# Expert pieces of a two-layer mixture-of-experts block issued in twos, on eight cores

**Profile.** One profiled execution on the slowest core, in us unless ns is written; L12 is line 12 of the kernel. 1 busy time (PEld: TensorE's weight loads), 2 busy tenths in 40 slices (PEclk: granted clock), 3 DMA queues, 4 the chain that ended last, 5 costly groups with the idle time before them and its releaser, 6 DMA issues. The chain is left out here.

```text
span 432.6 us, 8872 instructions; the slowest of 8 cores (419.6 to 432.6 us)
## 1 busy us (share of the span) xinstructions
PE 396.7 (92%) x3392; PEld 304.7 (70%) x3392; DVE 287.0 (66%) x862; ACT 216.3 (50%) x390; POOL 155.4 (36%) x182
## 2 busy tenths in 40 slices
PE   1799999999988999979999999999989989998974
PEld 0667774546677776547778888788878878887862
DVE  3546894243665884254778888878877877986741
ACT  1554224435651225741333756765665775666642
POOL 4400001001224100022425676665657665556430
PEclk9999997559995999998999999999999999999986
DMA  7993000000000000000000000000000000000000
GB/s 169 384 341 118 2 0 2 2 1 2 2 0 0 2 1 2 2 2 0 2 2 2 2 2 2 0 2 3 2 2 2 2 0 2 2 2 14 14 10 15
DMA packets 3770, 12.01 MB, mean 28 GB/s; under 512 B 272, under 2 KB 2576, under 8 KB 3472
## 3 DMA queue, kind: packets, MB, share of 16 engines
q1 hardware_dynamic: 3728, 11.44, 8.1%
HBM read 10.92 MB, written 0.52 MB: 26 GB/s over the span
## 5 line engine op out<-in xcount | busy, mean ns | idle before, releaser
L552 PE MATMUL ps<-s_ffn,hf 128*128 128x128 f32 x544 | 74.4, 282 | 4.5 <-DVE acc L1299 3.2
L552 PEld LDWEIGHTS ps<-s_ffn,hf 128*128 128x128 f32 x544 | 68.9, 196 | 11.4 <-issue 8.8
L1108 POOL TENSOR_TENSOR ln_v<-mv,s_start 128x2 f32<-128x2 f32 x40 | 7.8, 196 | 176.3 <-DVE mv L1224 175.3
L1155 POOL TENSOR_TENSOR rr<-rv,s_start 128x16 f32<-128x16 f32 x16 | 46.3, 2895 | 42.7 <-DVE rv L1479 42.7
L544 PE MATMUL ps<-xnT_high,up_high 128*128 128x512 f32 x88 | 47.8, 544 | 0.6 <-DVE acc L1299 0.6
L1464 DVE TENSOR_TENSOR Pr<-ps,s_attn 128x512 f32<-128x512 f32 x64 | 39.7, 683 | 8.3 <-PE ps L797 8.2
L915 ACT ACTIVATE hf<-ps 128x512 f32<-128x512 f32 x32 | 19.0, 599 | 47.9 <-PE ps L546 47.9
L935 ACT ACTIVATE Pr<-ps 128x768 f32<-128x768 f32 x32 | 25.6, 811 | 33.7 <-PE ps L636 33.4
L1035 ACT ACT_TABLE_LOAD x31 | 39.8, 1283 | 0.6
L546 PE MATMUL ps<-xnT_high,low_ffn 128*128 128x512 f32 x88 | 35.8, 406 | 0.0
L545 PE MATMUL ps<-xnT_low,up_high 128*128 128x512 f32 x88 | 35.7, 405 | 0.0
(11 more groups left out here) (147 smaller groups left out, 848.8 us busy)
## 6 DMA issues: line engine op xcount, KB each, us to landing
s_attn<-w_attn SPq DMA_DIRECT2D x1, 3402.0 KB, 20.7
s_ffn<-w_ffn SPq DMA_DIRECT2D x1, 2944.0 KB, 28.6
s_ffn<-w_ffn SPq DMA_DIRECT2D x2, 768.0 KB, 10.2
s_attn<-w_attn SPq DMA_DIRECT2D x1, 580.5 KB, 8.0
s_late<-w_late SPq DMA_DIRECT2D x1, 528.0 KB, 11.0
x_in<-x SPq DMA_DIRECT2D x2, 256.0 KB, 9.7
s_ffn<-w_ffn SPq DMA_DIRECT2D x2, 256.0 KB, 6.8
out<-R SPq DMA_DIRECT2D x4, 128.0 KB, 2.1
```

What stands on the lines that cost most here:

```text
L552: last = mm(dst[:, i * P:(i + 1) * P], lhs[j][:, k * P:(k + 1) * P], rhs_blocks[j], start=(j == 0), stop=(j == n - 1))
L1155: G.tensor_tensor(rr[:, :], rv[:, :], W["minus_half"][:, :], ALU.pow).then_inc(var_root, 1)
```

**Old kernel.**

| what | value |
|---|---|
| median of 3 runs | 431.37 us (428.05 to 431.77) |
| profiled execution: its own time / span of its slowest core | 434.38 us / 432.6 us |
| spans of the 8 cores | 419.6 to 432.6 us |
| mean granted TensorE clock, slowest core / the others | 0.939 / 0.966 to 0.979 |
| TensorE matmul (PE) busy | 396.7 us, 92% |
| TensorE weight load (PEld) busy | 304.7 us, 70% |
| VectorE (DVE) busy | 287.0 us, 66% |
| ScalarE (ACT) busy | 216.3 us, 50% |
| GpSimd (POOL) busy | 155.4 us, 36% |
| PE busy, 240 to 400 us | 155.4 of 160 us |

**Reference program.**

```
xn = layernorm(x)                                   # x: 32 x 256 x 128, f32
x  = x + attention0(xn)                             # 16 heads of 8, causal, ALiBi bias, softmax
       + experts0(xn)                               # 8 experts 128 -> 256 -> 128, silu, two chosen per token, 4 zero experts
xn = layernorm(x)
x  = x + retention(xn)                              # 4 layers in sequence: retention (8 heads of 16) and a gelu FFN
       + experts1(xn)                               # 8 experts + 1 shared: silu(x Wg) * (x Wu) (192 wide), then W_down
# for e in experts:  out += comb[:, e] * ( hidden(x, e) @ W_down[e] )
```

**Modification.** The two orders of pieces are regrouped. Before: first product, second product, first product, second product. After: both first products of a block, then both second products of an earlier expert. In the second part a count of PLAN now stands for two pieces, so a slot takes 0, 2 or 4 of them, and the counts are new: from step 3 to step 16, slots 0, 2 and 4 are empty, slots 1 and 5 take one pair, slot 3 one pair or none. VectorE gets one more wait ahead of add_experts.

```diff
--- before.py
+++ after.py
@@ -114,7 +114,7 @@
 
     order = [("up0", p, 0, 0), ("up0", p, 0, 1)]
     for e in range(1, E0):
-        order += [("up0", p, e, 0), ("down0", p, e - 1, 0), ("up0", p, e, 1), ("down0", p, e - 1, 1)]
+        order += [("up0", p, e, 0), ("up0", p, e, 1), ("down0", p, e - 1, 0), ("down0", p, e - 1, 1)]
     return order + [("down0", p, E0 - 1, b) for b in range(NB)]
 
 
@@ -129,8 +129,7 @@
             order += couple(0, 0) + couple(1, 2)
         order += couple(3 * pair + 2, 6 * pair + 4)
         for odd in range(2):
-            hidden = couple(3 * pair + 3 + odd, 6 * pair + 6 + 2 * odd)
-            order += [hidden[0], ("down", p, 2 * pair + odd, 0), hidden[1], ("down", p, 2 * pair + odd, 1)]
+            order += couple(3 * pair + 3 + odd, 6 * pair + 6 + 2 * odd) + [("down", p, 2 * pair + odd, b) for b in range(NB)]
     return order + [("down", p, E1, b) for b in range(NB)]
 
 
@@ -213,25 +212,25 @@
     (0, 5): [("in2", 3)], (1, 0): [("in3", 3), ("turn1", 3)], (1, 2): [("logits1", 1)], (1, 5): [("weights1", 1)],
 }
 PLAN = [
-    2, 1, 1, 1, 2, 2,
-    1, 1, 1, 1, 1, 1,
-    1, 1, 1, 1, 1, 1,
-    1, 1, 0, 1, 1, 1,
-    1, 1, 0, 1, 1, 1,
-    1, 1, 0, 1, 1, 1,
-    1, 1, 0, 1, 0, 1,
-    1, 1, 0, 1, 1, 1,
-    1, 1, 0, 1, 1, 1,
-    1, 1, 0, 1, 0, 1,
-    1, 1, 0, 1, 1, 1,
-    1, 1, 0, 1, 1, 1,
-    1, 1, 0, 1, 0, 1,
-    1, 1, 0, 1, 1, 1,
-    1, 1, 0, 1, 1, 1,
-    1, 1, 0, 1, 0, 1,
-    1, 1, 1, 1, 1, 1,
-    1, 1, 1, 0, 0, 0,
-    1, 0, 0, 0, 0, 0,
+    1, 1, 0, 1, 1, 0,
+    1, 1, 0, 1, 0, 0,
+    1, 0, 1, 0, 1, 0,
+    0, 1, 0, 1, 0, 1,
+    0, 1, 0, 0, 0, 1,
+    0, 1, 0, 0, 0, 1,
+    0, 1, 0, 1, 0, 1,
+    0, 1, 0, 0, 0, 1,
+    0, 1, 0, 1, 0, 1,
+    0, 1, 0, 0, 0, 1,
+    0, 1, 0, 0, 0, 1,
+    0, 1, 0, 1, 0, 1,
+    0, 1, 0, 0, 0, 1,
+    0, 1, 0, 1, 0, 1,
+    0, 1, 0, 0, 0, 1,
+    0, 1, 0, 0, 0, 1,
+    0, 1, 0, 1, 0, 1,
+    1, 1, 0, 0, 0, 0,
+    0, 0, 0, 0, 0, 0,
 ]
 
 
@@ -240,8 +239,8 @@
     out = {}
     for i, n in enumerate(PLAN):
         h, s = divmod(i, SLOTS)
-        out[h, s] = LAST.get((h, s), []) + queue[:n]
-        queue = queue[n:]
+        out[h, s] = LAST.get((h, s), []) + queue[:2 * n]
+        queue = queue[2 * n:]
     assert not queue
     return out
 
@@ -1506,6 +1505,7 @@
             def add_ffn(m):
                 c = m % 4
                 if m >= HALVES - 4:
+                    dve.wait_ge(mid_ready, m + 1)
                     add_experts(c)
                 dve.wait_ge(w2_ps, m + 1)
                 V.tensor_tensor(flat(R[:, two(c)]), flat(R[:, two(c)]), bank[5][:, 0:T], ALU.add).then_inc(ffn_added, 1)
```

**Estimate beforehand.** The prediction took TensorE to bound the kernel where the change acts. It summed 431.4 - 3 (adjacent first products) + 10.5 (slot 0) + 4 (slot 4) = 442.9 and took 442 us, range 431 to 451.

**Outcome.** The kernel now needs 5.8% more time.

The changed kernel took 455.80 us in the median of 4 runs (453.56 to 457.07), the kernel before 431.57 us beside it. The ratio is 1.0585, 95% interval 1.0497 to 1.0672: 24.2 us slower. Which clock a core is granted differs from one execution to the next, and the core that is granted least sets the time, so a median can move by some us where cores at the same clock do not differ.

What follows compares the result with a forecast made beforehand.

Steps and rivals of the forecast that it cites:

- Slower, since TensorE bounds the pipeline and any wait in its order lengthens the span: From 240 to 400 us TensorE is busy 155.4 of 160 us, so added waits lengthen the span; slower by over 1%: 0.75.
- About 3 us gained by first products that come right behind one another, and next to nothing in the opening: Some 28 couples become adjacent, first matmul 0.23 us instead of 0.34: about 3 us less; next to nothing in the opening.
- 10.5 us for TensorE's wait for the copy of Osb with slot 0 empty: Before the transposes of Osb, steps 3 to 16: TensorE stands some 0.75 us, 14 times, about 10.5 us more.
- 4 us for the wait of the output projection for Zt: Slot 4 empty: about eight more waits for Zt, 0.77 us each before, some shortened by slot 3's pair: 4 us.
- The number of pieces doesn't change, so nothing else pays this back: Whole kernel: with the same number of pieces, nothing else was expected to make up for the added waits; no size given.
- The order and the pairing were taken as free: Pieces' new order and pairs: the forecast named no cost for them, only about 3 us less from adjacent first products.
- The rival, a better clock that brings 426 us: Slowest core's clock rises from 0.939 and ScalarE and VectorE run ahead: about 426 us; faster by over 1%: 0.13.

**Why the prediction was wrong.**

The main cause of the measured outcome, 455.8 us for 431.6, is that the new slot counts leave empty the slots whose pieces covered waits in TensorE's order. A piece is one product of an expert, and a slot is a place between two stages of the pipeline where pieces run; in the changed kernel a slot takes no piece or two, never four. With the new order and the old slot counts the kernel took 427.7 us (0.991 of before); with the old order of the second block's pieces and the new slot counts it took 455.9 us. The slots that were emptied cost 23.8 us of the stretch from the first to the last copy of Osb (the retention's result, copied by ScalarE), and slot 3, where it holds a gate and its up together, another 4.7.

- **Slower, since TensorE bounds the pipeline and any wait in its order lengthens the span: right.** TensorE's busy time stayed (394.5 us for 396.7), and the pipeline's stretch from the first to the last copy of Osb grew from 189.1 to 215.4 us. The Trainium skill's "PSUM — Partial Sum Buffer", section "Engine vs sequencer instructions", has the rule behind it: matmuls start and complete in program order, so no later piece slips in front of a waiting one. The trace agrees: the last eight matmuls of the retention (L810) and the transposes of Osb started 1.12 us apart in 14 steps, and the next pieces, further back in the order, did not run in between.
- **About 3 us gained by first products that come right behind one another, and next to nothing in the opening: the size was right, the reason only in part, and the opening was not nothing.** The pieces' matmuls cost 2.9 us less in the stretch, with one piece more in it. A first product's first matmul takes 0.32 us to the next start behind another kind and 0.23 us behind its like, 23 times in the stretch: 2.1 us. But with the second block's old order and the new slot counts, where only 9 first products follow another, the pieces cost the same within 0.3 us. What gains is two pieces in one slot, of whichever kind. With the new order and the old slot counts the stretch gained nothing (189.0 us), and the opening, up to the first copy, was 3.9 us shorter on cores with like clocks; 1.9 of them match a wait of TensorE for VectorE's sum over the first block's experts, which fell from 3.2 to 1.3 us.
- **10.5 us for TensorE's wait for the copy of Osb with slot 0 empty: right.** The distance behind the last retention products went from 0.33 to 1.12 us, 14 times, in all 11.4 us.
- **4 us for the wait of the output projection for Zt, ScalarE's copy of its input, with slot 4 empty: near.** It was 5.4 us: with slot 4 empty the eight matmuls before the projection take 1.5 to 1.8 us to the next start, with a piece behind them mostly 0.8 to 0.9.
- **"The number of pieces doesn't change, so nothing else pays this back", and nothing else costs: this step failed.** The sum priced slots 0 and 4 and put slot 3 at nothing, save as cover for Zt. But slot 3 was emptied in 8 steps. There TensorE goes from the hidden product straight to the scores, which need VectorE's rotation and ScalarE's copy of the gates, Gs (4.0 us more), and is sooner at the product that needs gelu's result (3.0 us more). With one of slot 1's two pieces put into slot 3 in these steps (and a piece into slot 0) the two fell to 0.6 and 0. Another 4.7 us come from waits for xh (3.4) and xm (1.3), VectorE's normalised values. These 11.7 us were missing from the sum: 11.5 us over before were forecast, 24.2 measured.
- **The order and the pairing were taken as free: they cost where slot 3 holds a gate and its up.** VectorE then stands until silu is done, and all its later work is late. In the changed kernel, on a core with a clock of 0.978, timeline of all engines (start us, duration us, engine, line, operation, tiles, shape, count, and in brackets the idle time before and its releaser):

```profile
302.81 0.20 ACT L1034 ACTIVATE fetched<-s_start 128x1 f32<-128x1 f32 x1
302.92 0.58 ACT L962 ACTIVATE th<-ps 128x512 f32<-128x512 f32 x1
...
303.54 0.69 DVE L1377 TENSOR_TENSOR hf<-th,ps 128x512 f32<-128x512 f32 x1 [3.93 <-ACT th L962]
...
304.14 2.48 DVE L1463 TENSOR_TENSOR Pr<-ps,s_attn 128x512 f32<-128x512 f32 x4
...
308.92 0.60 DVE L1228 TENSOR_SCALAR xh<-R,mv,ln_r 128x128 f32<-128x128 f32 x2
...
309.58 0.44 PE L539 MATMUL ps<-s_start,xh 128*128 128x128 f32 x2 [0.67 <-DVE xh L1228]
```

  The silu waits behind gelu and a table load on ScalarE; VectorE stands 3.93 us, then its causal products, sums and xh follow, and TensorE stands 0.67 us for xh. In the changed kernel four steps have a gate and its up in slot 3: VectorE waits 3.4 to 3.9 us for silu four times, and four times the transposes of Osb take 1.1 to 1.3 us to the next start for 0.5 otherwise. With the old order of the second block's pieces and the new slot counts there are three, and three are late. All this is so on all eight cores. With the old slot counts a gate and its up never share slot 3, VectorE stands no longer than 0.4 us before it multiplies gate by up, and none is late (189.0 us for the stretch). So these 4.7 us too hang on the slot counts; the order makes one of the four. In all it adds 1.4 to 3.7 us to the stretch with the new slot counts, depending on the pair of cores compared.
- **The rival, a better clock that brings 426 us: no.** The slowest core's clock rose from 0.939 to 0.962 and its span still grew by 19.2 us.

What stays open: 2 of the 3.9 us by which the new order shortens the opening, and 0.7 us of the stretch's 26.3.

**What to carry to other kernels.**

When filler work is regrouped, list every slot that loses its filler, and for each the instruction right behind it and what that one waits for; each has its own price: the time until the producer's result can be used, less the work left in between (1.12 us from start to start around a copy of 0.60 us, where the matmuls alone took 0.33). List as well what the slots that take more now bring to the other engines: a gate with its up in one slot held VectorE for 3.9 us. A total that doesn't change says nothing: with the same pieces in fewer slots the pipeline took 215.4 us instead of 189.1. Moving a pair only moved the hole (10.0 us saved at one slot, 5.1 us of new wait at another); the gain from pieces back to back (2.9 us) is worth it only where no cover is given up.

**What the runs showed of the hardware.**

- The profile's idle time understates a stall: 0.72 us of idle before the transposes of Osb, but 0.79 us more from start to start. In the stretch PE's busy time rose from 183.9 to 191.6 us for the same matmuls, because the last one before a stall is shown with its whole duration (0.27 to 0.38 us) and not cut short by the next one's start; 8 matmuls were followed by a stall before, 48 after.
- A change of function on ScalarE cost one table load, 1283 ns in the mean of 31, and the next activation started 0.01 us behind it (activation to 291.54, load 291.56 to 292.84, next at 292.85). The Trainium skill's "ScalarE: Activation LUTs", section "What ACT_TABLE_LOAD costs", gives the same 1283 ns and a drain of about 1380 ns beside it; no such drain shows around these loads, and the measurement decides.
